# Three PSUM banks for the second attention pass, one for the extra work, and ScalarE's queue for half of the rows of maxima

## The diff under test

The second pass gets a third bank of `psT`, and its tiles rotate over three banks through the whole loop. The extra work in the loop keeps one bank, so each piece waits until the piece just before it has been emptied; before and after the loop the extra work goes on in two banks, the second of which is the third bank of `psT`. The tables are rewritten: many pieces stand a few steps later, some earlier, and their distances from each other change. The rows of maxima of the second half (`M1`) are sent by ScalarE's queue at step 8 of a unit (`rows1`); SyncE keeps those of the first half. The counting of labels (`C`) moves to the end of the third unit of a sequence, and the routing notes and slots to the first steps of the fourth.

```diff
-NS = 3
+NS, NB = 3, 3
...
-EVERY = [(2, "parts1"), (4, "M1"), (5, "evac1"), (5, "turned1"), (13, "recip"), (14, "parts0"), (16, "evac0"),
-         (16, "M0"), (18, "turned0"), (22, "normal")]
-POST = {0: [(8, "wos"), (25, "O0"), (27, "O1"), (28, "R0"), (29, "s20"), (30, "O2"), (32, "O3"), (33, "R1"),
-            (34, "s21"), (35, "a20"), (35, "O4"), (37, "n20"), (37, "O5")],
-        1: [(0, "n21"), (1, "R2"), (1, "n22"), (1, "O6"), (2, "s22"), (2, "n23"), (3, "mod0"), (6, "O7"), (7, "R3"),
-            (8, "s23"), (9, "a21"), (9, "T2a"), (10, "T2b"), (11, "n24"), (12, "n25"), (13, "n26"), (14, "n27"),
-            (15, "mod1"), (20, "T2c"), (21, "T2d"), (23, "G"), (25, "GT"), (26, "route0"), (27, "route1"),
-            (28, "route2"), (29, "gapexp"), (31, "C"), (32, "notes"), (33, "slots0"), (34, "slots1")],
-        3: [(n, f"scat{t}") for t, n in enumerate((2, 6, 10, 14, 18, 25, 29, 33))]}
+EVERY = [(2, "parts1"), (5, "evac1"), (5, "M1"), (5, "turned1"), (8, "rows1"), (13, "recip"), (14, "parts0"),
+         (16, "evac0"), (16, "M0"), (17, "turned0"), (22, "normal")]
+POST = {0: [(8, "wos"), (27, "O0"), (29, "O1"), (30, "R0"), (31, "s20"), (31, "O2"), (33, "O3"), (34, "R1"),
+            (35, "s21"), (35, "O4"), (36, "a20"), (37, "n20"), (37, "O5")],
+        1: [(0, "n21"), (0, "R2"), (1, "n22"), (1, "s22"), (1, "O6"), (2, "n23"), (3, "mod0"), (3, "O7"), (4, "R3"),
+            (7, "s23"), (8, "a21"), (9, "T2a"), (10, "n24"), (11, "n25"), (11, "T2b"), (12, "n26"), (13, "n27"),
+            (14, "mod1"), (20, "T2c"), (22, "T2d"), (24, "G"), (26, "GT"), (27, "route0"), (28, "route1"),
+            (29, "route2"), (30, "gapexp")],
+        2: [(36, "C")],
+        3: [(0, "notes"), (1, "slots0"), (2, "slots1")] +
+           [(n, f"scat{t}") for t, n in enumerate((6, 9, 12, 15, 18, 25, 28, 31))]}
 PRE = {0: [(7, "s10"), (9, "s11"), (11, "s12"), (13, "s13"), (17, "a10"), (19, "a11"), (22, "n10"), (23, "n11"),
            (24, "n12"), (25, "n13")],
-       1: [(27, "Ta"), (28, "Tb"), (29, "n14"), (30, "n15"), (30, "QK0a"), (31, "n16"), (31, "rope0a"), (32, "n17"),
-           (33, "QK0b"), (34, "rope0b"), (34, "rot0"), (35, "Tc"), (36, "QK1a"), (37, "rope1a"), (37, "p00a"),
-           (37, "Td")],
-       2: [(0, "p00b"), (0, "rest0a"), (1, "QK1b"), (1, "rest0b"), (2, "rope1b"), (2, "rot1"), (2, "p10a"),
-           (3, "p10b"), (4, "low0"), (5, "p01a"), (6, "p01b"), (6, "rest1a"), (7, "QK2a"), (7, "rest1b"),
-           (8, "rope2a"), (8, "p11a"), (9, "p11b"), (10, "low1"), (10, "QK2b"), (11, "rope2b"), (11, "rot2"),
-           (13, "QK3a"), (14, "rope3a"), (16, "p02a"), (17, "p02b"), (17, "rest2a"), (18, "rest2b"), (18, "p12a"),
-           (19, "p12b"), (19, "QK3b"), (20, "rope3b"), (21, "low2"), (22, "rot3"), (24, "V0"), (25, "p03a"),
-           (26, "p03b"), (26, "rest3a"), (27, "rest3b"), (28, "p13a"), (29, "V1"), (29, "p13b"), (30, "low3"),
-           (33, "V2")],
-       3: [(1, "V3"), (8, "V4"), (13, "V5"), (20, "V6"), (26, "V7")]}
+       1: [(28, "Ta"), (30, "Tb"), (31, "n14"), (32, "n15"), (32, "QK0a"), (33, "n16"), (33, "rope0a"), (34, "n17"),
+           (35, "QK0b"), (36, "rope0b"), (36, "rot0"), (37, "Tc")],
+       2: [(0, "QK1a"), (1, "rope1a"), (1, "p00a"), (2, "p00b"), (2, "rest0a"), (2, "QK1b"), (3, "rest0b"),
+           (3, "rope1b"), (4, "rot1"), (4, "p10a"), (5, "p10b"), (6, "low0"), (7, "Td"), (7, "p01a"), (8, "p01b"),
+           (9, "rest1a"), (9, "QK2a"), (10, "rest1b"), (10, "rope2a"), (11, "p11a"), (12, "p11b"), (12, "QK2b"),
+           (13, "low1"), (13, "rope2b"), (14, "QK3a"), (15, "rot2"), (15, "rope3a"), (18, "p02a"), (19, "p02b"),
+           (19, "rest2a"), (20, "rest2b"), (20, "p12a"), (19, "QK3b"), (21, "p12b"), (20, "rope3b"), (23, "low2"),
+           (25, "rot3"), (28, "p03a"), (29, "p03b"), (29, "rest3a"), (30, "rest3b"), (26, "V0"), (31, "p13a"),
+           (32, "p13b"), (33, "low3"), (29, "V1"), (31, "V2"), (34, "V3")],
+       3: [(1, "V4"), (3, "V5"), (20, "V6"), (25, "V7")]}
...
-M_SEQ = [("MT",)] + [u for n in SETUP_PE for u in uses(n, -1, 0)]
-M_SEQ += [("R", b, f) for f in range(2) for b in range(B)]
-M_SEQ += [u for n in sorted(FIRST_PASS) for x in FIRST_PASS[n] for u in uses(x, -1, NU - 1)]
-for _b in range(B):
-    M_SEQ += [u for g in range(NU) for _, n in steps(_b, g) for u in uses(n, _b, g)]
-M_SEQ += [u for n in POST_STEPS for u in uses(n, B, 0)]
-M_USE = {u: k for k, u in enumerate(M_SEQ)}
-assert len(M_USE) == len(M_SEQ)
+SETUP_USES = [("MT",)] + [u for n in SETUP_PE for u in uses(n, -1, 0)]
+SETUP_USES += [("R", b, f) for f in range(2) for b in range(B)]
+SETUP_USES += [u for n in sorted(FIRST_PASS) for x in FIRST_PASS[n] for u in uses(x, -1, NU - 1)]
+LOOP_USES = [u for b in range(B) for g in range(NU) for _, n in steps(b, g) for u in uses(n, b, g)]
+TAIL_USES = [u for n in POST_STEPS for u in uses(n, B, 0)]
+
+
+def bank_uses():
+
+    out, count = {}, [0, 0]
+    for seq, n in ((SETUP_USES, 2), (LOOP_USES, 1), (TAIL_USES, 2)):
+        for k, u in enumerate(seq):
+            count[k % n] += 1
+            assert u not in out
+            out[u] = (k % n, count[k % n])
+    return out
+
+
+M_USE = bank_uses()
+SETUP_LAST = [u for u in SETUP_USES if M_USE[u][0] == 1][-1]
...
-        psT = ctx.enter_context(nc.psum_tensor("psT", [P, 2, BANK], F32))
+        psT = ctx.enter_context(nc.psum_tensor("psT", [P, NB, BANK], F32))
         psO = ctx.enter_context(nc.psum_tensor("psO", [P, BANK], F32))
-        psM = ctx.enter_context(nc.psum_tensor("psM", [P, 2, BANK], F32))
-        psM_bf16 = [psM[:, i, :].bitcast(BF16) for i in range(2)]
+        psM = ctx.enter_context(nc.psum_tensor("psM", [P, BANK], F32))
+        banks = [psM[:], psT[:, NB - 1]]
...
         def use(name):
-            k = M_USE[name]
-            return k % 2, k // 2 + 1
+            return M_USE[name]
...
-            def max_rows(u, hf):
-                emptied(sp, (f"M{hf}", u))
-                cols = slice(BANK * hf, BANK * (hf + 1))
+            def max_rows(u):
+                emptied(sp, ("M0", u))
                 for part in range(2):
-                    sp.dma_start(stk[MROW + part:MROW + part + 1, u % 2, 0, :, cols],
-                                 mT[HU * part:HU * part + HU, cols]).then_inc(mrow_ready[u % 2][hf], 16)
+                    sp.dma_start(stk[MROW + part:MROW + part + 1, u % 2, 0, :, 0:BANK],
+                                 mT[HU * part:HU * part + HU, 0:BANK]).then_inc(mrow_ready[u % 2][0], 16)
...
                 if u:
                     sums_to(u - 1)
-                max_rows(u, 1)
-                if u:
                     sums_from(u - 1)
                     recip_to(u - 1)
                 if g != 2 and u + 2 < UNITS:
@@ -455,7 +464,7 @@
                 if u:
                     recip_from(u - 1)
                 if ahead:
-                    max_rows(u + 1, 0)
+                    max_rows(u + 1)
...
+            def max_rows(u):
+                emptied(act, ("M1", u))
+                for part in range(2):
+                    act.dma_start(stk[MROW + part:MROW + part + 1, u % 2, 0, :, BANK:S],
+                                  mT[HU * part:HU * part + HU, BANK:S]).then_inc(mrow_ready[u % 2][1], 16)
+
...
-                nc.scalar.activation(prob[:, (u * UT + n) % NPROB, 0:w], psT[:, n % 2, 0:w], ACT.Exp,
+                nc.scalar.activation(prob[:, (u * UT + n) % NPROB, 0:w], psT[:, (u * UT + n) % NB, 0:w], ACT.Exp,
                                      scale=DK ** -0.5).then_inc(exp_done, 1)
...
+                elif name == "rows1":
+                    max_rows(unit(b, g))
...
+                if (u, n) == (0, NB - 1):
+                    emptied(pe, SETUP_LAST)
                 w = e - a
                 for m, h in enumerate(heads):
-                    out = psT[:, n % 2, w * m:w * (m + 1)]
+                    out = psT[:, (u * UT + n) % NB, w * m:w * (m + 1)]
                     ins = mm(out, stk[:, s, 1, h, P * j:P * (j + 1)], stk[:, s, 0, h, a:e], start=True, stop=True)
...
-                pe.wait_ge(exp_done, u * UT + (end + 3))
+                pe.wait_ge(exp_done, u * UT + (end + 1 + NB))
```

More of the change, by code:

```diff
@@ L438, in _ @@
                 stack(0, 1, w, 0)
-            max_rows(0, 0)
+            max_rows(0)
             for u in range(UNITS):
@@ L604, in keep_causal @@
                 j, _, a, e, heads = ATT_TILES[n]
-                pool.wait_ge(exp_done, u * UT + n + 3)
+                pool.wait_ge(exp_done, u * UT + n + 1 + NB)
                 at = prob[:, (u * UT + n) % NPROB, 0:(e - a) * len(heads)].rearrange("p (h w) -> p h w", h=len(heads))
@@ L628, in _ @@
         def _(act):
-            act.sem_inc(exp_done, 2)
+            act.sem_inc(exp_done, NB)
             act.wait_ge(c_in, 16)
@@ L637, in evac_T @@
                 if name[1] == "2":
-                    nc.scalar.copy(out, psM[:, bank]).then_inc(bank_free[bank], 1)
+                    nc.scalar.copy(out, banks[bank]).then_inc(bank_free[bank], 1)
```

(52 more changed lines are left out.)

## What the kernel has to compute

```python
h = _layernorm(x) * (1 + ca) + sa
q, k, v = rope(proj(h, Wq)), rope(proj(h, Wk)), proj(h, Wv)
scores = where(causal, q @ k.T / sqrt(16), -inf)
x = x + ga * ((softmax(scores) @ v) @ Wo.T)
h = _layernorm(x) * (1 + cb) + sb
logits = h @ Wg + bg                    # 8 experts, top 2, softmax of the two
slot = running count of the expert's tokens, dropped over 640
y = sum over the two of weight * (silu(d @ W1) * (d @ W2)) @ W3
x = x + gb * y
```

## The kernel as it stood

| | before |
|---|---|
| median of three runs | 1316.01 us |
| profiled execution: its time, its span | 1309.35 us, 1307.5 us |
| TensorE busy over the span | 1078.8 us (83%) |
| VectorE, ScalarE, GpSimd busy | 751.6, 596.7, 480.8 us |
| second pass L1076: idle of TensorE just before it | 31.4 us, of it 16.4 until ScalarE's exponentials L675 |
| granted TensorE clock, mean | 0.933 |

### Its profile

The page is one execution under the profiler, slowest core; times in us unless marked ns, Lnnn a source line. Parts: engine busy times, 40 slices in busy tenths (PEclk is TensorE's granted clock), DMA queues, the critical chain, the costliest instruction groups (busy, mean ns, idle before and its releaser), DMA issues. The chain is left out here.

```text
span 1307.5 us, 19639 instructions
## 1 busy us (share of the span) xinstructions
PE 1078.8 (83%) x7084; PEld 673.3 (51%) x7084; DVE 751.6 (57%) x1655; ACT 596.7 (46%) x1163; POOL 480.8 (37%) x657
## 2 busy tenths in 40 slices
PE   5598898879998889898889894607888898898896
PEld 3243343326333235333335320506888898888896
DVE  4379786675786566795657850215463562553642
ACT  2206566554665554665546563105252351442531
POOL 3502265233456434366425355341213123033032
PEclk9789999999999899998989988757999999999998
DMA  9620213221224311233311212105145154153321
GB/s 291 204 94 26 60 60 115 64 56 37 75 91 143 96 55 39 74 110 105 101 44 48 79 55 67 62 6 158 21 138 144 23 150 124 36 158 75 116 41 21
DMA packets 83299, 113.05 MB, mean 86 GB/s; under 512 B 11769, under 2 KB 70276, under 8 KB 83204
## 3 DMA queue, kind: packets, MB, share of 16 engines
q1 hardware_dynamic: 69124, 83.33, 20.8%
q0 software_dynamic: 14080, 28.48, 8.6%
HBM read 77.51 MB, written 37.26 MB: 88 GB/s over the span
## 5 line engine op out<-in xcount | busy, mean ns | idle before, releaser
L794 DVE TENSOR_REDUCE mx<-psS 128x1 f32<-128x512 f32 (+3 forms) x608 | 379.3, 657 | 182.8 <-PE psS L1063 106.5
L675 ACT ACTIVATE ring<-psT 128x512 f32<-128x512 f32 (+1 forms) x608 | 333.1, 576 | 253.5 <-PE psT L1076 250.0
L1076 PE MATMUL psT<-stk 98*128 98x512 bf16 (+3 forms) x768 | 232.6, 339 | 31.4 <-ACT ring L675 16.4
L1060 PE MATMUL psS<-stk 96*128 96x512 bf16 (+3 forms) x768 | 240.3, 337 | 11.5 <-DVE mx L794 9.7
L1372 PE MATMUL psH<-dT,w_hi 128*128 128x320 f32 x1024 | 233.3, 313 | 15.0 <-DVE hm L1499 10.5
L607 POOL TENSOR_SCALAR_AFFINE_SELECT ring<-ring 128x128 f32<-128x128 f32 (+2 forms) x352 | 120.2, 356 | 236.7 <-ACT ring L675 229.1
L1372 PEld LDWEIGHTS psH<-dT,w_hi 128*128 128x128 f32 x1024 | 174.1, 190 | 20.4 <-DVE hm L1499 14.4
L1076 PEld LDWEIGHTS psT<-stk 98*128 98x128 bf16 x768 | 67.7, 98 | 220.2 <-ACT ring L675 143.3
L1095 PE MATMUL psO<-ring,va 128*17 128x512 f32 (+3 forms) x1536 | 167.2, 508 | 15.9 <-POOL ring L607 12.1
L1335 POOL DMA_INDIRECT out<-eo,place x40 | 62.4, 1561 | 292.6 <-DVEq L1487 252.5
L1372 PE MATMUL psH<-dT,w_lo 128*128 128x320 f32 x512 | 158.8, 310 | 0.0
(11 more groups left out here) (151 smaller groups left out, 1305.4 us busy)
## 6 DMA issues: line engine op xcount, KB each, us to landing
ring<-in_w SPq DMA_DIRECT2D x48, 512.0 KB, 6.8
scr<-parts POOLq DMA_DIRECT2D x16, 768.0 KB, 4.3
stk<-scr SPq DMA_DIRECT2D x64, 192.0 KB
stk<-scr SPq DMA_DIRECT2D x64, 128.0 KB
rsum<-rsums_d SPq DMA_DIRECT2D x64, 128.0 KB, 3.7
disp<-attnT SPq DMA_DIRECT2D x8, 660.0 KB
dx<-disp SPq DMA_DIRECT2D x8, 660.0 KB, 5.4
x_rows<-in_x SPq DMA_DIRECT2D x4, 1024.0 KB, 6.1
```

The source lines that it names most:

```text
L675: nc.scalar.activation(prob[:, (u * UT + n) % NPROB, 0:w], psT[:, n % 2, 0:w], ACT.Exp, scale=DK ** -0.5).then_inc(exp_done, 1)
L794: v.tensor_reduce(mx[:, s, heads[0]:heads[0] + nh, i], psS[:, k % NS, 0:w * nh].rearrange("p (h w) -> p h w", h=nh), AX.X, ALU.max).then_i ...
L1060: ins = mm(out, stk[0:MROW, s, 0, h, P * i:P * (i + 1)], stk[0:MROW, s, 1, h, a:e], start=True, stop=not diag)
L1076: ins = mm(out, stk[:, s, 1, h, P * j:P * (j + 1)], stk[:, s, 0, h, a:e], start=True, stop=True)
```

## Expected

TensorE was taken to set the pace of the attention loop, about 700 us, so only its waiting time could be won. Savings of 39 us less costs of 20 gave about 19 us won: 1297 us, between 1273 and 1318.

## Measured

New time over old: 1.0130, so slower.

| | before | after |
|---|---|---|
| median | 1316.28 us (4 runs) | 1331.43 us (1329.33 to 1335.52, 4 runs) |
| ratio, 95% interval | | 1.0130 [1.0099, 1.0160]: slower by 1.3% |
| profiled execution: time, span | 1309.35, 1307.5 us | 1329.33, 1327.5 us |
| attention loop, first to last exponential | 702.0 us | 718.8 us |
| start and tail with the experts | 98.8 and 506.7 us | 100.5 and 508.2 us |

Ratios are of fast runs: one run in four of the kernel with the new tables alone, further down, was slow (1318.33 us) and counts in its median but not in its ratio. In the profiled executions the loop took 16.8 us more and the rest 3.2 us; the medians differ by 15.2 us, since the profiled execution before was 7 us under its kernel's median and the one after 2 us.

What follows compares the result with a forecast made beforehand.

Steps and rivals of the forecast that it cites:

- The single bank: Extra work in the attention loop: each piece waits for the one before; 24 pairs at 0.6 us cost 14 us, clock 3.
- The third bank: Second pass of the attention loop: saves 9 of 13.3 us of waits for the exponentials and 12 us of hidden delays.
- hidden delays: Second pass: each weight load late for the exponentials delays the next tile by a tenth of a microsecond; 12 us won.
- The 6 us of clock: Attention loop: each TensorE gap lowers the clock, to 0.66 around one of them; 6 us more won.
- The rows by ScalarE's queue: Second-half rows no longer queue behind SyncE's transfers, winning 6 of 13.3 us; issuing on ScalarE costs a remaining 3 us.
- The later output projection: Attention loop: output projection two steps later saves 6 of 13.8 us of TensorE's wait for the normalised output.
- The path to the slower side: VectorE empties the single bank a step later at some 110 pieces: 55 us lost, 1332 us; slower by over 1%: 0.13.
- the 39 us: Attention loop: all forecast savings together, from exponentials, hidden delays, rows, output projection and clock; 39 us.

## Looking back

### Why the prediction was wrong

The change made the kernel 1.3% slower, 1331.43 us against 1316.28, where 1297 us was forecast. The main cause is the exchange of a bank: the extra work in the loop (projections, transposes, output projection, routing) lost its second PSUM bank, and what the second pass got for it, a third bank, was worth nothing measurable there. With two and two banks and everything else of the change kept, the kernel took 1301.87 us.

Four kernels, each one step from the last, part the change, by their ratios to the kernel before. The new tables alone gave 0.9882. With ScalarE's queue for half of the rows it was 0.9907. With a single bank for the extra work it was 1.0106, and with the third bank for the second pass, which is the whole change, 1.0130. Only the first and the third of these steps are clear of the noise.

**The single bank was forecast at 17 us: about 14 of waits and 3 of clock. It cost about 26, give or take 9.** The kernel with two banks for the second pass and one for the extra work had a ratio of 1.0106 to the kernel before, with two and two 0.9907, which is 2.0 points. The times alone barely tell 26 from 17; the waits do. The waits to write that bank until VectorE and ScalarE had emptied it are 29.2 us in the changed kernel, in 28 waits; those for the rope alone are 21.1 us in 18 waits, 1.2 us each where 0.6 was assumed. The step that failed is the size of one wait. It was reckoned from the emptying itself, two passes of 0.68 us; but VectorE doesn't begin when the bank is full. Its program has the next maximum first, and TensorE makes the scores of that maximum after it has filled the bank. In one place of the changed kernel's trace the bank was full at 372.90 us, VectorE sat idle until it could take the maximum at 373.44, and the rope began at 374.05. At all 24 rope tiles of the loop it began 1.0 to 2.0 us after the bank was full, each time behind a maximum. A distance of one step between filling and filling again is therefore little slack: much of the step passes before the emptying starts. The Trainium skill states on the page "TensorE: Matmul & The Clock Gate", under "Architectural detail: the array is 16× 32×32, not 1× 128×128", that VectorE's queue is a strict FIFO; the trace agrees, with 0.54 us in which VectorE sat idle while a full bank stood behind a maximum in its program.

**The third bank was forecast at 21 us: 9 of 13.3 us of waits for the exponentials and 12 of hidden delays. It gave nothing that can be measured.** With the single bank already there, a third bank for the second pass moved the ratio from 1.0106 to 1.0130; a gain of more than about 6 us is outside the intervals. This is the largest miss of the sum, and two steps failed. The hidden delays were an estimate of a tenth of a microsecond for each late weight load, with no row behind that tenth; those loads' waits for the exponentials fell from 107.8 to 75.3 us between these two kernels, and the time didn't follow. The Trainium skill says, on the same page and in the same section, that TensorE's queue can pull weight loads ahead of matmuls in flight. That fits: a weight load that waits isn't yet a matmul that waits. And the visible waits for the exponentials were no longer there to be won: the new tables had brought them from 13.3 to 8.1 us, and with the single bank they were 2.8, perhaps because TensorE's stalls there give ScalarE time to catch up, which isn't shown. In the traces the waits for rows of maxima are longer with the third bank, 26.7 us against 21.8.

**The 6 us of clock that shorter gaps were to give back weren't there either.** The granted clock of the loop was 0.96 before and 0.95 after, and the gaps, taken together, grew: TensorE's waits in the loop rose from 75.5 to 96.5 us.

**The rows by ScalarE's queue were forecast to win 6 us and cost 3. The waits for them rose from 13.3 to 26.7 us, and no comparison shows that the queue changed the time.** Here the direction of the wait was wrong. The transfer stands behind the exponential of step 8 and is needed at step 11, and the transposes that it carries come a step later than before. But sent by SyncE again, with everything else changed, the waits were 17.6 us and the ratio 1.0134, that of the whole change; with two and two banks the two queues gave 0.9907 (ScalarE) and 0.9882 (SyncE); in the kernel before, the move alone gave 1.0032 [0.9996, 1.0067]. None of the three comparisons is clear of no effect. So a wait total can double with no loss that the times show: in part the wait moves. With SyncE the waits for the rows over the whole loop were 10.3 us less (18.6 against 28.9), but all waits of TensorE only 4.6 us less (91.9 against 96.5). The Trainium skill, "DMA: Bandwidth & Descriptors", section "Rules for kernel authors", says that spreading transfers over issuing engines doesn't help bandwidth and only saves issue time. The traces agree as far as they go: issuing one takes 583 ns on ScalarE's queue in the changed kernel and 601 ns on SyncE's in the kernel before, and no time was won.

**The later output projection was forecast to save 6 us of 13.8, and as a wait that was right.** The wait is 8.1 us in the changed kernel, 5.8 with two and two banks. The new tables as a whole were worth more than that: alone, with the banks and the queue as before, they gave a ratio of 0.9882, about 16 us. The prediction read them as the price of the single bank and didn't look for a gain in them.

**The path to the slower side was named, with 1332 us, but its odds were set at 13%.** It put VectorE a whole step late at most of some 110 pieces, 55 us of new waits against 39 won. In fact the new waits were about half of that, at 28 places, and the 39 us weren't there either. That its 1332 us lies beside the measured 1331.43 is luck: both of its terms were too large.

**What stays open** is how much of the single bank's 26 us is clock, and why freeing it earlier won so little. In the two traces that differ only in one or two banks for the extra work, the loop with one is 20.1 us longer (709.6 against 689.5), TensorE's waits 19.6 us longer (87.0 against 67.4) and its clock no lower (0.97 against 0.96), so there the loss is waits alone. But the traced run with one bank was its kernel's shortest, 1318.68 us against a median of 1327.07, and had the highest clock, 0.940 against 0.924 to 0.934. With the bank freed after the rope's first product, which makes queries and keys come out otherwise, the rope's waits fell by 10 us, but the time only from 1331.43 to 1327.64 us: TensorE was busy 6.0 us longer in that loop for the same instructions, at a clock of 0.94 against 0.95, and why isn't shown. Nor was the single bank timed with the old tables, or a third bank beside two banks for the extra work.

### What to carry to other kernels

A PSUM bank is worth what its stream would wait without it. Here a steady stream whose consumer kept up got nothing measurable from a third buffer, while a stream of odd pieces, emptied by an engine with other work queued ahead, lost 2.0 points by going from two buffers to one. To price a single buffer, don't take the duration of the emptying; find in the consumer's program what stands ahead of it, and whether the producer itself has to make that first. And when a change couples a new schedule with a new allocation, time the schedule alone: here the schedule gained 1.2% (ratio 0.9882), and the exchange of banks cost 2.2 points (0.9907 to 1.0130), more than the schedule had gained.

### What was not expected of the hardware

In the changed kernel a VectorE product of 128 x 512 elements with one operand in PSUM took 0.63 to 0.69 us at every place in the loop, 0.68 in the median. In the kernel whose second rope product reads two tables in SBUF, that product took 0.67 to 0.68 us at all 24 places in the loop, but in the start of the kernel one of them took 3.85 us, from 38.60 to 42.45, while GpSimd ran two products of its own over the same stretch (39.30 to 40.68 and 40.53 to 41.89). The Trainium skill, "SBUF — State Buffer", section "Terms", says that the two engines share a port pair, that one holds it for a whole instruction and that the other is blocked meanwhile. This one row is in line with it in its end, 0.56 us after GpSimd's second product; but VectorE's product began 0.70 us before GpSimd's first, so the row doesn't show who held the ports, and no run here tests it.
